# Blocks with two experts begin at the 36th block of the work list in place of the 42nd

**Profiler page.** How to read it: one execution, slowest core, us unless ns; L and a number is a source line. 1 busy time by engine, 2 the same in 40 slices (tenths; PEclk the granted TensorE clock), 3 DMA queues, 4 the chain that set the end, 5 groups by cost and what they waited for, 6 DMA issues and landing times.

```text
span 1099.3 us, 19708 instructions
## 1 busy us (share of the span) xinstructions
PE 1042.4 (95%) x6568; PEld 606.9 (55%) x6568; DVE 755.1 (69%) x1811; ACT 584.9 (53%) x1124; POOL 420.3 (38%) x493
## 2 busy tenths in 40 slices
PE   6999999999999899899899999999999999999994
PEld 6765344564434333343344433346668998666994
DVE  4699997677678877778977699533476555655541
ACT  3564557647665888757565766561332333544320
POOL 2020413715532244221244621445636833444333
PEclk9999999999999999999999999999999999999998
DMA  6335121322315566542153341134343532222222
GB/s 190 122 99 157 38 80 57 102 67 68 99 59 162 173 199 194 165 133 72 46 143 97 104 122 37 35 69 87 89 102 86 111 54 49 44 39 39 41 34 26
DMA packets 85731, 101.49 MB, mean 92 GB/s; under 512 B 17632, under 2 KB 73312, under 8 KB 85632
## 3 DMA queue, kind: packets, MB, share of 16 engines
q1 hardware_dynamic: 70752, 80.60, 25.6%
q0 software_dynamic: 14880, 19.64, 9.5%
HBM read 55.76 MB, written 41.14 MB: 88 GB/s over the span
## 4 chain that ended last, share of the span: by engine, by line
PE 55%; DVE 24%; DMA 11%; issue 5%; ACT 2%; SPq 2%; POOL 1%; POOLq 0%; DVEq 0%; ACTq 0%
DVE psum L1860 10%; DMA out<-yout,labels 8%; PE psum L2098 8%; PE psum L2131 7%; PE psum L2168 7%; PE psum L2146 6%; PE psum L2084 6%; DVE mx L1862 4%; PE psum L2105 3%; PE psum L2050 3%; PE psum L2064 3%; PE psum L2071 2%; DMA out<-yout,second_rows 1%; PE psum L2067 1%; PE psum L1995 1%
## 5 line engine op out<-in xcount | busy, mean ns | idle before, releaser
L1341 ACT ACTIVATE probs_mem<-psum 128x512 f32<-128x512 f32 (+1 forms) x608 | 307.5, 584 | 149.9 <-PE psum L2084 148.5
L1860 DVE CUSTOM_DVE_ANT_1 psum<-psum,masking 128x640 f32<-128x640 f32 (+3 forms) x256 | 256.8, 1044 | 36.2 <-PE psum L2067 35.7
L1182 POOL TENSOR_SCALAR_AFFINE_SELECT probs_mem<-probs_mem 128x512 f32<-128x512 f32 x128 | 83.3, 651 | 277.2 <-ACT probs_mem L1341 277.0
L2084 PE MATMUL psum<-stack_mem 98*128 98x512 bf16 (+3 forms) x768 | 173.1, 328 | 7.9 <-DVE mx L1860 4.8
L1241 POOL DMA_INDIRECT out<-yout,labels x68 | 108.6, 1597 | 176.1 <-DVE yout L1940 67.9
L2098 PE MATMUL psum<-probs_mem,v 128*17 128x512 f32 (+3 forms) x1536 | 161.2, 498 | 3.3 <-POOL probs_mem L1182 1.8
L2084 PEld LDWEIGHTS psum<-stack_mem 98*128 98x128 bf16 x768 | 65.2, 98 | 106.0 <-DVE mx L1860 29.1
L1862 DVE TENSOR_REDUCE mx<-psum 128x4 f32<-128x512 f32 (+2 forms) x96 | 96.9, 1041 | 18.1 <-PE psum L2072 14.7
L2064 PE MATMUL psum<-stack_mem 96*128 96x512 bf16 x256 | 94.6, 385 | 13.2 <-DVE mx L1860 10.1
L2131 PE MATMUL psum<-w_mem,blockT 128*128 x200 | 95.3, 599 | 3.1 <-issue 1.7
L1365 ACT ACTIVATE gated<-psum 128x512 f32<-128x512 f32 x46 | 27.5, 597 | 105.5 <-PE psum L2131 63.8
(11 more groups left out here) (246 smaller groups left out, 1726.1 us busy)
## 6 DMA issues: line engine op xcount, KB each, us to landing
block<-routed SPq DMA_DIRECT2D x68, 129.0 KB, 2.2
w_mem<-in_w13T SPq DMA_DIRECT2D x16, 512.0 KB, 5.3
qk_parts<-w_mem SPq DMA_DIRECT2D x16, 384.0 KB, 2.6
stack_mem<-qk_parts SPq DMA_DIRECT2D x32, 192.0 KB, 3.3
w_mem<-in_x SPq DMA_DIRECT2D x8, 512.0 KB, 5.1
out<-w_mem SPq DMA_DIRECT2D x8, 512.0 KB, 3.9
x_late<-out SPq DMA_DIRECT2D x8, 512.0 KB, 5.3
stack_mem<-qk_parts SPq DMA_DIRECT2D x32, 128.0 KB, 2.9
```

The costliest lines, as they stand in the source:

```text
L1182: e.affine_select(pb[:, :, q0:q0 + P], pb[:, :, q0:q0 + P], [[0, GRP], [1, P]], ALU.is_ge, 0.0, base=0, channel_multiplier=-1).then_inc(se ...
L1341: e.activation(probs[m % 2][:, hh:hh + n, q0:CH], grid(turn[step][0][:, 0:n * (CH - q0)], n), ACT.Exp, scale=float(HD) ** -0.5).then_inc(s ...
L1860: e.tensor_tensor_reduce(keys, keys, masked(w), 1.0, -3e38, ALU.add, ALU.max, to).then_inc(sem["max"], 1)
L2084: m = e.matmul(bk[:, i * (CH - q0):(i + 1) * (CH - q0)], s[0:STACK + NMAX, kt // TPR, GRP, kt % TPR * P:(kt % TPR + 1) * P], s[0:STACK + N ...
```

**Timings so far.**

| what | us |
|---|---|
| median of 3 runs (lowest, highest) | 1103.32 (1100.05, 1103.72) |
| the profiled execution: its time, its span | 1101.08, 1099.3 |
| busy over the span: TensorE, VectorE, ScalarE, GpSimd | 1042.4, 755.1, 584.9, 420.3 |
| indirect adds with `labels` (line 1241), 68 of them: busy, mean | 108.6, 1.597 |

**Computes.**

```python
    logits = jnp.einsum('th,eh->te', h, gate_w)
    rprobs = jax.nn.softmax(logits.astype(jnp.float32), axis=-1)
    topw, topi = jax.lax.top_k(rprobs, TOPK)          # TOPK = 2, E = 8
    topw = topw / jnp.sum(topw, axis=-1, keepdims=True)
    wfull = jnp.zeros((T, E), jnp.float32).at[jnp.arange(T)[:, None], topi].set(topw)
    for e in range(E):
        w1 = w13[e, :FFN]
        w3 = w13[e, FFN:]
        g = jax.nn.silu(h @ w1.T) * (h @ w3.T)
        out = out + jnp.einsum('tf,hf->th', g, w2[e]) * wfull[:, e:e + 1]
    return x + out.reshape(B, S, HID)
```

**Modification.** In the last group the mixed blocks are put into the work list one by one at places 35, 37, ... 49. At 35, 37 and 39 (and then at every second place) the blocks between them are the last six of the third group; only then come the whole ones of the last group. Before, they stood at 41, 43, ... 55 with whole blocks of the last group between them. How many blocks there are of each kind, and what each computes, stays. The table of the experts of the blocks is sized by a number in place of `MIXED`, and the wait for a free buffer of the second matrix asks whether block w - 4 is mixed.

```diff
-MIXED = sum(NB[:LAST])
-MIXED_BLOCKS = range(MIXED, MIXED + 2 * (NB[LAST] - SURE), 2)
 NMIXED = NB[LAST] - SURE
 NHALF = 2 * NMIXED
 
-WORK = [(gi, c) for gi in range(LAST) for c in range(NB[gi])] + [
-    (LAST, c) for c in itertools.chain(*((SURE + i, i) for i in range(NMIXED)), range(NMIXED, SURE))]
+EARLIEST = sum(NB[:LAST]) - NMIXED + 2
+WORK = [(gi, c) for gi in range(LAST) for c in range(NB[gi])] + [(LAST, c) for c in range(SURE)]
+for i in range(NMIXED):
+    WORK.insert(EARLIEST + 2 * i, (LAST, SURE + i))
+MIXED_BLOCKS = range(EARLIEST, EARLIEST + 2 * NMIXED, 2)
...
-        bexp_mem = sb("bexp", [1, MIXED + SURE + NHALF], I32)
-        bexp = [bexp_mem[:, sum(NB[:i]):MIXED + SURE if i == LAST else sum(NB[:i + 1])] for i in range(len(GROUPS))]
-        bexp_half = bexp_mem[:, MIXED + SURE:]
+        whole = sum(NB[:LAST]) + SURE
+        bexp_mem = sb("bexp", [1, whole + NHALF], I32)
+        bexp = [bexp_mem[:, sum(NB[:i]):whole if i == LAST else sum(NB[:i + 1])] for i in range(len(GROUPS))]
+        bexp_half = bexp_mem[:, whole:]
...
-                    q.wait_ge("down_mm", w - 3 if w - 4 >= MIXED else 0)
+                    q.wait_ge("down_mm", w - 3 if mixed(w - 4) else 0)
```

**Forecast.** Serial adds bound the last stage: six whole blocks paced at 4.67 us, not TensorE's 5.51 (28.0 against 33.1 us), bring the last add about 5 us earlier; taking 4.7 gives 1098.6 us, range 1095.0 to 1102.8.

**Outcome.** The kernel needs nearly the same time, 0.39% less.

The changed kernel took 1097.13 us (median of 14 runs, 1095.28 to 1102.0), the kernel before beside it 1102.57 us (14 runs, 1098.83 to 1106.62). The ratio is 0.9961 with a 95% interval of 0.9943 to 0.9979: faster by some 4.3 us, 2.3 to 6.3. (The difference of the two medians is 5.4 us.) The profiled executions have spans of 1099.3 us before and 1094.4 us after.

A forecast was written before the change was run, and what follows sets the result against it.

The forecast's parts named there:

- Direction and size: Whole kernel: 4.7 us gain to 1098.6 us; faster by over 0.3% 0.68, within 0.3% 0.25, slower 0.07.
- What bounds the stage: Last stage after attention: serial adds into the output are soon alone the chain of waits, from 962 us to the end.
- TensorE's end stays: End of the last stage: TensorE's last matmuls still end at 1084.6 us, as the change moves no work.
- The sum of the adds: Last stage: first double add near 906.7 us, 39 steps of 4.67 us, last add at 1088.8, about 5 us earlier.
- The lower of its two sums: Adds in the last stage: if steps in whole blocks run slower, at 4.8 us, the gain is 4.2 us.
- leaves room for it: End of the last stage: TensorE's unchanged end, 1084.6 us, allows the last add to come about 5 us earlier.
- The price: Before the 36th block's transposes (889.17): last group's rows needed six blocks earlier; last scatter at 878.58 leaves a few us.
- The other side that it named: Before the 36th block: last scatters slip some 10 us, TensorE and adds stand still, about 1107 us; slower given 0.07.

**Why the prediction was right, and in which terms it was off.**

The main cause. The adds of finished blocks into the output run one at a time, some 4.7 us from one to the next, and a mixed block (two experts, 64 rows each) needs two. In the last stage mixed and whole blocks stand by turns for a while. A mixed and a whole block take TensorE 12.0 us and the adds 14, so the adds fall behind; a whole block takes TensorE 5.52 us and the adds about 4.7, so they catch up behind the turns. With six more whole blocks behind the turns the last add started 5.46 us after TensorE's last matmul instead of 9.20; this distance is called the lag. With the second adds left out the two orders were alike: lags of 4.23 and 4.17 us, spans of 1093.1 and 1093.0 us. So the order shortens the lag by nothing else. With the turns put back and the other edits kept the kernel took 1102.03 us, ratio 1.0002 (0.9985 to 1.0019).

- **Direction and size: right.** It forecast 1098.6 us, 4.7 us less than before, and the kernel took 1097.13, by the ratio 4.3 us less (2.3 to 6.3). That they meet so closely is in part luck, as the sum below shows.
- **What bounds the stage: right.** It said that the adds alone are the chain of waits from 962 us to the end. In the trace every add from 944 us on started 0.8 to 1.3 us after the landing of the one before, so the chain is even longer, and after the change it is so from 910 us on. The kernel with the second adds left out and the old order took 1096.81 us, ratio 0.9968: as much as the change brings, within the intervals.
- **"TensorE's end stays": right.** From block 30's transposes to the last matmul TensorE took 223.0 us before and 223.0 after, and as much with the turns six places later than before, and with no second adds. The backlog of the adds never reached TensorE.
- **The sum of the adds: right in form, the step mis-sized.** It took 4.67 us from one add to the next in the new order and put the last add at 1088.8; it started at 1088.77. Two errors cancel there. The step was 4.70, which over 39 steps is 1.4 us later, and the whole stage ran 1.27 us earlier in that execution than in that of before, with the same planned order up to that point. That shift is luck: 1.19 us of it is there 15 us after the start of the execution. Without it the gain in the traces is 3.7 us and not 5, and against the other trace with the turns where they were before (lag 7.24 us) it is 1.8. The lower of its two sums, 4.2 us for a step of 4.8 in the whole blocks, was nearer.
- **TensorE's end "leaves room for it": right, with 1.2 us to spare.** The lag was 4.2 us at the least, without any second add, because the down matmuls of the last two blocks stand back to back and their adds come in series. So of the 5.0 us that second adds cost before in the traces, the change took back 3.7.
- **The price: right.** It said that the last scatter (issued at 878.58) and a fetch would leave a few us before the 36th block's transposes. Its fetch went out at 880.1 and took 2.4 us, and the transposes were at 887.90: 5 us were left. The other side that it named, TensorE standing still before the rows are there, didn't come about here (the last scatter went out at 877.25), but it is real: with the turns four blocks earlier still, TensorE waited 16.9 us and the kernel took 1113.83 us, ratio 1.0125.
- **What isn't a straight line.** It let each whole block behind the turns win back 0.84 us (5.51 of TensorE less 4.67 of an add). By that, turns six places later than before should leave a lag of 14.2 us. They left 9.5, and the kernel was 3.0 us slower (ratio 1.0027, 1.0008 to 1.0046). With the turns at the very end the lag was 16.9 us and the kernel 6.6 us slower. What makes the difference is the length of the single steps, 4.49 to 4.76 us on average from one order to the other, and two traces of the very same order gave lags of 9.2 and 7.2 us. Why one add lands in 3.6 us and another in 5.2 wasn't settled.

The Trainium skill, "DMA: Bandwidth & Descriptors", section "Anatomy of one DMA — SWDGE (gpsimd) path", puts a fixed cost of about 2 us on every transfer from GpSimd, most of it the wait until memory confirms the last write. By its formula 128 KB would land in an estimated 2.3 us. The adds here took 3.8 us (median) from issue to landing, so these adds are slower than that, and the measured one decides. In kind the traces agree: a second add, which writes only 64 of the 128 rows, took no less than 2.67 us and mostly about as long as a full one (a median of 3.7 beside 3.8 us in the last stage of the kernel after), so halving a transfer doesn't halve the time of a serial chain here.

**What to carry to other kernels.**

Where a serial resource is slower than the bounding engine for one kind of work and faster for the other, put the slow kind as early as its inputs allow: the backlog is then paid back under work that is needed anyway. Read the gain from the lag between the last unit's compute and its last transfer, and read the floor of that lag too, since it caps the gain. And look up when the inputs of the moved work are ready: of the five places tried here the best was 5 us from a stall, and four blocks earlier a stall of 16.9 us made the kernel 16.7 us slower than the best (medians of 1113.83 and 1097.13 us). And when a chain of waits seems to change engines, count which block each wait belongs to: here the chain was put down to TensorE up to 1065 us, though the adds had been serial since 905.

**What the runs showed of the hardware.**

- Adds of mixed blocks late in the turns follow each other faster, though the instruction is the same: with the turns at the very end 2.70 to 3.18 us to landing for the last four adds of double ones (issued at 1082.08, 1085.97, 1094.46 and 1097.95), against 3.8 as the median. The 53 halves have 3392 places for 2944 rows, so some hold few rows or none; that these are the fast ones is likely and was not shown.
- Single executions reached block 30 at 860.30 to 865.85 us, with no difference in TensorE's planned order up to there. Between the kernels before and after nearly all of the 1.27 us was there at the start. The same 32 matmuls of TensorE, before and after (start, length, instruction):

```profile
15.19 7.07 PE L1995 MATMUL psum<-w_mem 128*128 128x256 f32 x32
```

```profile
14.00 7.07 PE L1997 MATMUL psum<-w_mem 128*128 128x256 f32 x32
```

  Another part is the granted clock of TensorE: the stretches of before and of the kernel with the turns at 47 (start:end, length, busy us of PE, PEld, DVE, ACT and POOL, granted clock, DMA share, GB/s):

```profile
550.00:700.00 150.00, 143.75 (x945) 60.78 (x945) 121.64 (x275) 96.09 (x204) 59.42 (x74) 1.00 0.33 92
```

```profile
550.00:700.00 150.00, 143.88 (x930) 59.58 (x927) 120.32 (x268) 93.10 (x197) 58.35 (x73) 0.98 0.33 92
```

  0.98 over 150 us is 3 us of clock, and block 30's transposes came at 861.58 and 864.26. A difference of a few us between two single traces is therefore no effect of a change until it is seen inside the stage that was changed.
- The granted clock goes with the time of whole executions too. Of the 14 of the kernel after, those with a mean granted clock of 0.992 to 0.994 had spans of 1093.5 to 1095.6 us (and one of 1100.3), those with 0.988 to 0.990 spans of 1097.4 to 1099.8 us. The mean clock of these 14 was 0.9914, that of the 42 executions of the kernel before beside the experiments 0.9902. By these figures an estimated 1 us of the gain of 4.3 may go with the clock; whether the new order has a part in the clock was not shown.
